# Token table of a routed feed-forward kernel built in two parts, and the chain that finds each tile's expert cut in two around tile 2's rows

### Which function is being tuned?

```python
def _L0_ffn_ref(x, Wg, W1, b1, W2, b2):
    TOP_K = 2
    ...
    S = jax.nn.sigmoid(xt @ Wg)
    G, I = jax.lax.top_k(S, TOP_K)
    h = jax.nn.gelu(jnp.einsum('nd,edf->enf', xt, W1) + b1[:, None, :])
    y = jnp.einsum('enf,efd->end', h, W2) + b2[:, None, :]
    combine = jnp.zeros((N, E), dtype=x.dtype).at[jnp.arange(N)[:, None], I].add(G)
    out = jnp.einsum('ne,end->nd', combine, y)
    return out.reshape(b, l, d)
...
x = x + _L0_conv_ref(_ln_c(x), L0_conv_w1, ...)
t = _to_tokens(x)
t = t + _L0_ffn_ref(_ln_t(t), L0_ffn_Wg, L0_ffn_W1, L0_ffn_b1, L0_ffn_W2, L0_ffn_b2)
```

### What does the change do?

The table is built in two parts. VectorE makes the tile masks of tiles 0 to 3 (128 columns instead of 1280) ahead of the row masks, and those of the other 36 tiles behind them. TensorE multiplies the table of tiles 0 to 3 into one bank, runs 8 filler products where there were 16, and then multiplies the rest of the table into another bank. GpSimd gathers tiles 0 to 3 as soon as the first part is ready, and waits for the rest ahead of tile 4. `places` is cut in two: `owners` makes the mask that the gates need, then VectorE takes the gates of tiles 0 and 1, tile 2's turned rows and its gate, and then does the remaining part of `places`, which finds each tile's expert.

```diff
--- before.py
+++ after.py
@@ -86,6 +86,7 @@
 QUART = 2 * NBLK // 4
 NYB = 4
 RETIRE = range(6, TILES - 6, 6)
+AHEAD = 4
 
 X_ROWS = [(0, 2), (2, 4), (4, 6), (6, 8), (8, 12), (12, 16)]
 TINY = 1e-30
@@ -318,6 +319,7 @@
         hot_done = sem("hot_done")
         gate_read = sem("gate_read")
         table_mm = sem("table_mm")
+        ahead_done = sem("ahead_done")
         table_done = sem("table_done")
         spare_zero = sem("spare_zero")
         g_in = [sem(f"g_in{i}") for i in range(UNROLL)]
@@ -526,7 +528,7 @@
                 scales(b)
 
 
-            pool.wait_ge(table_done, 1)
+            pool.wait_ge(ahead_done, 1)
             pool.wait_ge(spare_set, 32)
             pool.wait_ge(t_out, 16 * B)
             pool.wait_ge(xn_out, 16 * B)
@@ -536,6 +538,8 @@
 
             def gather(i):
                 g = i % UNROLL
+                if i == AHEAD:
+                    pool.wait_ge(table_done, 1)
                 if i >= UNROLL:
                     pool.wait_ge(gate_read, i - (UNROLL - 1))
                 nc.gpsimd.indirect_dma_start(
@@ -686,7 +690,7 @@
                     turned_hi(n + 1)
                 for h in quarters_at(n):
                     if h == 3 * QUARTERS:
-                        act.wait_ge(table_mm, 1)
+                        act.wait_ge(table_mm, 2)
                     split_hi(h)
                 act.wait_ge(bias_in[n % NBIAS], 32 * (n // NBIAS + 1))
                 act.wait_ge(l1_mm, n + 1)
@@ -851,19 +855,25 @@
                               skip_group_check=True)
             m.then_inc(prefix_mm, 1)
 
-            def token_table():
+            def token_table(bank, tiles):
 
                 for k in range(2 * NBLK):
                     if k % QUART == 0:
                         pe.wait_ge(hot_done, k // QUART + 1)
-                    m = pe.matmul(ps[:, 7, 0:TCOL], hot[:, :, k], pay[:, 1, :, k], start=(k == 0), stop=(k == 2 * NBLK - 1))
+                    m = pe.matmul(ps[:, bank, tiles], hot[:, :, k], pay[:, 1, tiles, k], start=(k == 0), stop=(k == 2 * NBLK - 1))
                 m.then_inc(table_mm, 1)
 
-            token_table()
-
-
-            for k in range(16):
-                pe.matmul(ps[:, 3, :], c16[:, C16["ones"]], c16[:, 0:512], start=True, stop=True)
+            token_table(7, slice(0, AHEAD))
+
+
+            def filler(n):
+
+                for _ in range(n):
+                    pe.matmul(ps[:, 3, :], c16[:, C16["ones"]], c16[:, 0:512], start=True, stop=True)
+
+            filler(8)
+            pe.wait_ge(pay_done, 3)
+            token_table(6, slice(AHEAD, TCOL))
             def turn(n):
 
                 g = n % UNROLL
@@ -1338,24 +1348,44 @@
             flat = lambda x: x.rearrange("p a k -> p (a k)")
             link(v.tensor_scalar(place16[:, 0], minus_row, -1.0, None, ALU.mult))
             dve.wait_ge(wide_set, 1)
-            v.tensor_tensor(out=pay[:, 0], in0=tiles_wide, in1=over_tiles(flat(place16[:, 1])),
-                            op=ALU.is_equal).then_inc(pay_done, 1)
+
+            def pay_mask(tiles):
+
+                n = tiles.stop - tiles.start
+                return v.tensor_tensor(out=pay[:, 0, tiles], in0=tiles_wide[:, tiles],
+                                       in1=flat(place16[:, 1]).unsqueeze(1).broadcast_to([P, n, 2 * NBLK]), op=ALU.is_equal)
+
+            def pay_tokens(tiles):
+
+                n = tiles.stop - tiles.start
+                return v.tensor_tensor(out=pay[:, 1, tiles].rearrange("p i (a k) -> p i a k", a=TOP_K),
+                                       in0=pay[:, 0, tiles].rearrange("p i (a k) -> p i a k", a=TOP_K),
+                                       in1=tok16[:, :].unsqueeze(1).unsqueeze(1).broadcast_to([P, n, TOP_K, NBLK]), op=ALU.mult)
+
+            pay_mask(slice(0, AHEAD)).then_inc(pay_done, 1)
             dve.wait_ge(pay_done, 1)
-            v.tensor_tensor(out=pay[:, 1].rearrange("p i (a k) -> p i a k", a=TOP_K),
-                            in0=pay[:, 0].rearrange("p i (a k) -> p i a k", a=TOP_K),
-                            in1=tok16[:, :].unsqueeze(1).unsqueeze(1).broadcast_to([P, TCOL, TOP_K, NBLK]), op=ALU.mult)
+            pay_tokens(slice(0, AHEAD))
             for j in range(4):
                 part_of = slice(j * QUART, (j + 1) * QUART)
                 v.tensor_tensor(out=hot[:, :, part_of], in0=iota_wide,
                                 in1=flat(place16[:, 0])[:, part_of].unsqueeze(1).broadcast_to([P, P, QUART]),
                                 op=ALU.is_equal).then_inc(hot_done, 1)
+            pay_mask(slice(AHEAD, TCOL)).then_inc(pay_done, 1)
+
+            def tokens_of(bank, tiles):
+
+                n = tiles.stop - tiles.start
+                link(v.scalar_tensor_tensor(out=found[:, tiles], in0=ps[:, bank, tiles], scalar=0.0,
+                                            in1=cc("minusrow").broadcast_to([P, n]), op0=ALU.is_lt, op1=ALU.mult))
+                return v.scalar_tensor_tensor(out=idx[:, tiles], in0=ps[:, bank, tiles], scalar=cc("spare"),
+                                              in1=found[:, tiles], op0=ALU.add, op1=ALU.add)
 
             dve.wait_ge(table_mm, 1)
-            link(v.scalar_tensor_tensor(out=found[:, :], in0=ps[:, 7, 0:TCOL], scalar=0.0,
-                                        in1=cc("minusrow").broadcast_to([P, TCOL]), op0=ALU.is_lt, op1=ALU.mult))
-            v.scalar_tensor_tensor(out=idx[:, :], in0=ps[:, 7, 0:TCOL], scalar=cc("spare"), in1=found[:, :],
-                                   op0=ALU.add, op1=ALU.add).then_inc(table_done, 1)
-            def places():
+            tokens_of(7, slice(0, AHEAD)).then_inc(ahead_done, 1)
+            dve.wait_ge(pay_done, 2)
+            pay_tokens(slice(AHEAD, TCOL)).then_inc(pay_done, 1)
+
+            def owners():
 
 
                 tiles = cc("tiles").unsqueeze(2).broadcast_to([P, TCOL, E])
@@ -1370,6 +1400,10 @@
                 link(v.tensor_tensor(out=texpl, in0=tiles, in1=by_tile(at_last), op=ALU.is_equal))
                 link(v.tensor_tensor(out=owner, in0=owner, in1=texpf[:, :, :], op=ALU.subtract))
                 link(v.tensor_tensor(out=owner, in0=owner, in1=texpl, op=ALU.add))
+
+            def places():
+
+                by_tile = lambda x: x.unsqueeze(1).broadcast_to([P, TCOL, E])
                 link(v.tensor_tensor(out=texpl, in0=texpl, in1=by_tile(nth), op=ALU.mult))
                 link(v.tensor_tensor(out=texpf[:, :, :], in0=texpf[:, :, :], in1=texpl, op=ALU.add))
                 link(v.tensor_reduce(out=texpc[:, :], in_=texpf[:, :, :], axis=AX_X, op=ALU.add))
@@ -1385,7 +1419,7 @@
 
             def rows_T(n):
                 dve.wait_ge(xThi_done, n + 1)
-                if n >= 2:
+                if n >= 3:
                     gate_of(n)
                 at = xT[:, n % 2, :]
                 v.tensor_tensor(out=cut(at[:, C:2 * C], n), in0=cut(xT_ps, n), in1=cut(at[:, 0:C], n), op=ALU.subtract).then_inc(xT_done, 1)
@@ -1394,11 +1428,15 @@
                 split_lo(h)
             rows_T(0)
             split_lo(QUARTERS_FIRST - 1)
+            dve.wait_ge(table_mm, 2)
+            tokens_of(6, slice(AHEAD, TCOL)).then_inc(table_done, 1)
             rows_T(1)
-            places()
+            owners()
             for n in range(2):
                 gate_of(n)
             rows_T(2)
+            gate_of(2)
+            places()
 
             def halves(n):
                 s = n % 2
```

### What does the profiler show before the change?

How to read it: one execution, slowest core, us unless ns; L and a number is a source line. 1 busy time by engine, 2 the same in 40 slices (tenths; PEclk the granted TensorE clock), 3 DMA queues, 4 the chain that set the end, 5 groups by cost and what they waited for, 6 DMA issues and landing times.

```text
span 328.0 us, 8710 instructions
## 1 busy us (share of the span) xinstructions
PE 302.8 (92%) x3018; PEld 228.6 (70%) x3018; DVE 246.7 (75%) x669; ACT 182.4 (56%) x522; POOL 163.7 (50%) x165
## 2 busy tenths in 40 slices
PE   7999999999614889999999999999999999999992
PEld 7778634567513387888888888888888888877761
DVE  4998978669898599788888989897865656565541
ACT  4556486616865275666667676767444444445430
POOL 6324922437520625664347575657664545436343
PEclk9999999999955799999999999999999999999998
DMA  7500000002379576878777877884364343424321
GB/s 210 193 3 1 0 2 1 0 32 90 106 262 313 109 247 204 219 194 201 199 191 183 220 188 201 201 222 83 70 99 85 64 83 59 74 58 60 63 34 12
DMA packets 36362, 39.63 MB, mean 121 GB/s; under 512 B 8448, under 2 KB 32992, under 8 KB 36320
## 3 DMA queue, kind: packets, MB, share of 16 engines
q1 hardware_dynamic: 29344, 29.63, 30.3%
q0 software_dynamic: 6976, 9.46, 17.0%
HBM read 29.89 MB, written 9.18 MB: 119 GB/s over the span
## 4 chain that ended last, share of the span: by engine, by line
PE 72%; DMA 11%; DVE 11%; issue 2%; POOLq 1%; ACT 1%; POOL 0%
PE ps L933 16%; DMA out<-xt,idx 9%; PE ps L918 8%; PE ps L922 8%; PE ps L920 8%; PE ps L934 8%; PE ps L778 7%; PE ps L759 3%; PE ps L872 2%; PE ps L787 2%; PE ps L791 2%; PE ps L794 2%; DMA fb<-xn_rows,idx 2%; PE ps L731 1%; PE ps L826 1%
## 5 line engine op out<-in xcount | busy, mean ns | idle before, releaser
L696 ACT ACTIVATE fb<-ps,b1t 128x128 f32<-128x128 f32 (+7 forms) x312 | 82.0, 376 | 83.0 <-issue 80.7
L933 PE MATMUL ps<-wt,fb 128*128 x312 | 117.0, 379 | 0.0
L918 PE MATMUL ps<-fb,wt 128*128 128x128 f16 (+7 forms) x624 | 114.3, 214 | 2.4 <-DVE fb L1391 2.4
L922 PE MATMUL ps<-fb,wt 128*128 128x128 f16 (+7 forms) x624 | 114.3, 214 | 0.0
L920 PE MATMUL ps<-fb,wt 128*128 128x128 f16 (+7 forms) x624 | 114.2, 214 | 0.0
L553 POOL DMA_INDIRECT out<-xt,idx x39 | 66.7, 1711 | 82.8 <-DMA out<-xt,idx 39.6
L934 PE MATMUL ps<-wt,fb 128*128 x312 | 85.0, 272 | 0.0
L918 PEld LDWEIGHTS ps<-fb,wt 128*128 x624 | 61.0, 98 | 32.6 <-issue 2.8
L541 POOL DMA_INDIRECT fb<-xn_rows,idx x39 | 51.0, 1309 | 28.5 <-issue 11.3
L920 PEld LDWEIGHTS ps<-fb,wt 128*128 x624 | 60.4, 98 | 3.3
L922 PEld LDWEIGHTS ps<-fb,wt 128*128 x624 | 60.4, 98 | 0.0
(11 more groups left out here) (208 smaller groups left out, 402.9 us busy)
## 6 DMA issues: line engine op xcount, KB each, us to landing
wt<-w SPq DMA_DIRECT2D x32, 512.0 KB, 3.9
b2t<-b SPq DMA_DIRECT2D x39, 128.0 KB, 3.5
xn_rows<-wt SPq DMA_DIRECT2D x8, 264.0 KB, 3.3
out<-xt SPq DMA_DIRECT2D x8, 256.0 KB, 2.1
xt<-x_tok SPq DMA_DIRECT2D x4, 256.0 KB, 4.5
xt<-x_tok SPq DMA_DIRECT2D x2, 512.0 KB, 7.6
b1t<-params SPq DMA_DIRECT2D x39, 4.0 KB, 2.6
fb<-xn_rows,idx POOLq DMA_INDIRECT x39, 3.8
```

Of the source, the lines that this page charges most:

```text
L696: a = nc.scalar.activation(hid[:, s, f * P:f * P + ROWS[n]], h_ps(s)[:, f * P:f * P + ROWS[n]], ACT.Gelu_apprx_tanh, bias=b1t[:, n % NBIAS ...
L918: pe.matmul(dst, hi, xT[:, s, c * P:c * P + rows], start=(c == 0 and f % 4 == 0), stop=False, skip_group_check=True)
L922: m = pe.matmul(dst, lo, xT[:, s, c * P:c * P + rows], start=False, stop=(c == DC - 1), skip_group_check=True)
L933: pe.matmul(y_ps(s), hhi[:, s, f * P:(f + 1) * P], w, start=(f == 0), stop=False)
```

### How long did it take before?

| what | value |
| --- | --- |
| time, median of 3 runs (lowest to highest) | 329.61 us (329.45 to 334.69) |
| span of the profiled execution, first to last instruction | 328.0 us |
| mean granted TensorE clock, as a share of full speed | 0.966 |
| TensorE matmuls (PE), busy share | 302.8 us, 92% |
| VectorE (DVE), busy share | 246.7 us, 75% |
| ScalarE (ACT), busy share | 182.4 us, 56% |
| GpSimd (POOL), busy share | 163.7 us, 50% |

### What did the forecast say?

From 127 us TensorE hardly waits, so the prediction counted only how much earlier its steady stretch starts: about 1.0 to 1.3 us, taken as 329.6 - 1.2 = 328.4 us, with a range of 327.2 to 329.9 us.

### Faster or slower?

Run time went up by 1.1%.

The changed kernel took 333.77 us (median of 6 runs, 332.08 to 337.84) beside 329.63 for the kernel before (median of 6, 329.40 to 334.69). The ratio is 1.0113, with a 95% interval of 1.0066 to 1.0160: slower by about 1.1%, where 328.4 us had been predicted. Some executions of either kernel fall into a slower state (here those of 334.69 and 337.84 us); the ratios leave these out and so are not the quotients of the medians. The profiled execution took 332.33 us, and its span is 330.5 us beside 328.0.

The account below looks back on a forecast made before the run.

Parts of the forecast that it names:

- strongest rival: TensorE's clock ahead of tile 0: its rise one tile later doubles a 2.9 us first layer, giving 331.3 us; no separate chance.
- The step of the gather: Chain ahead of tile 0: row masks 1.25 us earlier, table another 0.3, minus 0.2 for the gather meeting weight loads.
- these 1.35 us: Start of tile 0 on TensorE: about 1.35 us earlier, through earlier masks, table and first gather.
- tile 2's first layer near 118.3 us: TensorE at tile 2: first layer starts near 118.3 us instead of 120.78, as the rest of VectorE's chain moves behind.
- a slack of 0.45 us ahead of tile 3: Ahead of tile 3: about 0.45 us of slack is used up before the steady stretch, which starts 1.0 to 1.3 us earlier.

### Why was the prediction wrong?

**The main cause: TensorE's clock was at half speed when tile 0 started, and with the chain that finds each tile's expert cut in two nothing absorbed the delay.** The prediction named the clock as its strongest rival, with 331.3 us, but counted it at nothing in its sum and left it outside its range, which ended at 329.9 us. Before, 6.2 us of unbroken long filler products ended right ahead of tile 0's turn (TensorE's transposition of the tile's gathered rows); the clock came to full speed within 110 to 111 us, and tile 0's first layer took 3.17 us to the first GELU. The change halves the filler and puts 32 products of 36 columns behind it, after which TensorE waits 1.6 us for the gather. TensorE in the changed kernel (start, us, what, idle before):

```profile
101.70 2.48 PE L863 MATMUL ps<-wt 128*128 128x4 f16 x32 [6.91 <-DVE wt L1370]
104.04 3.57 PE L872 MATMUL ps<-c 128*128 128x512 f16 x8
107.41 2.65 PE L863 MATMUL ps<-wt 128*128 128x36 f16 x32
111.67 0.69 PE L882 MATMUL ps<-cst,fb 128*128 128x128 f32 x2 [1.61 <-DMA fb<-xn_rows,idx]
```

TensorE's rows are busy without a gap from 101.70 to 110.06 us, and yet the granted clock stays at 0.50 until 116; the first layer takes 4.41 us, the high half of tile 2's turned rows comes 1.17 us later (120.27 beside 119.10), and the steady stretch, which begins with tile 4's turn and in which TensorE hardly waits, starts 1.75 us later (129.36 beside 127.61). With fillers in the gaps from the first table to tile 0 the clock stayed at full speed, the first layer took 3.18 us, and the ratio to the kernel before was 1.0022 (0.9975 to 1.0068) beside 1.0113 (1.0066 to 1.0160). Sixteen fillers alone, without the gaps behind them filled, did not help (1.0131): the clock came up at 107 to 108 us and fell again within 114 to 115.

The price that the rival had for the clock was not what happened either: it let the rise come a whole layer later, for 2.9 us, but in the trace it came in the middle of tile 0's first layer and cost 1.24 us (4.41 - 3.17). That 331.3 is nearer to the measured 333.77 than 328.4 is therefore in part luck.

The Trainium skill says in "TensorE: Matmul & The Clock Gate", Part 1: The HAM clock gate, that half rate is the engine's resting state, that activity releases it, and that the moment varies from run to run of the same kernel. On the first and the last the traces agree: in the kernel before TensorE is idle from 96 to 102 us at a clock of 0.50, and in three variants of the changed kernel with 16 fillers, alike up to there on TensorE, the rise came within 107 to 108 us in two and within 109 to 110 in the third. The release by activity alone this case does not bear out, and the measurement decides: the 8.36 us of busy rows above did not bring the clock up.

**The step of the gather was mis-sized.** The prediction let the masks, the table and the gather start earlier, by 1.25, 0.3 and about 1.55 us; measured are 1.18, 0.37 and 1.62. It then took back 0.2 us for contention. Contention took 1.29: the first gather was in flight for 6.67 us in place of 5.38 and landed at 111.62 beside 111.95. With the bias loads of tiles 1 to 3 held back until tile 0's rows had been turned, it landed 3.3 us after its issue, so it was these loads that the earlier gather ran into, and not the weight loads that the prediction had in mind. The Trainium skill says in "DMA: Bandwidth & Descriptors", Queues, rings and completion order, that each DMA engine takes turns between the queues that have work for it; a gather on GpSimd's queue that slows down beside loads on SyncE's queue is in line with that.

**Tile 0 did not start earlier.** Forecast were 1.35 us; it started at 113.40 beside 113.48. Everything behind it in the prediction rested on these 1.35 us.

**The cut in that chain cost more than was allowed for it.** The prediction expected tile 2's first layer near 118.3 us, and the rest of the chain, 1.75 us, ahead of the hidden halves of tiles 0 and 1 (VectorE's split of the hidden layer into a high and a low part). The halves were to start 0.55 us earlier than before, which is what it left of tile 0's 1.35 us, and a slack of 0.45 us ahead of tile 3 was to make up for part of that, so that the steady stretch came 1.0 to 1.3 us earlier: a net price of 0.05 to 0.35 us for the cut. With the cut alone, in a kernel whose clock and table were those of before, VectorE stood idle for 0.60 us ahead of tile 2's high half with the rest of the chain still to do, and the halves started 0.82 us later, about as the prediction had it. But the steady stretch started 0.74 us later, so the slack gave back 0.08 us and not 0.45. Of the 0.74, 0.13 are a later start of tile 0 in that execution, which leaves 0.61 for the cut. TensorE's idle 1.32 us ahead of tile 2 fell to 0.26, and it waited 0.79 us for the halves and 0.54 us for tile 3's rows instead.

**Sum.** The steady stretch was forecast about 1.15 us earlier and came 1.75 us later. Of these 2.9 us, 1.27 are the start of tile 0 (0.08 us earlier in place of 1.35), 1.24 the first layer of tile 0 at half clock, and 0.4 the cut (0.61 in place of about 0.2).

The losses by the clock and by the cut belong together. From tile 0's first product to tile 4's turn the kernel before takes 14.13 us, and so does the changed kernel with its clock held and its chain uncut; with the cut in the chain each of the two takes 14.74. With the cut, a slower first layer counts in full: 1.24 us more of it gave 1.22 us in the changed kernel (15.96), and 2.47 us more gave 2.44 with the bias loads held back (17.18). Without the cut it does not: in the kernel before with half its filler the layer took 2.65 us longer and the stretch 1.68. There VectorE, busy with the whole chain, took tile 2's turned rows 1.10 us after they were ready (120.20 beside 119.10), which absorbed about the rest. The times say the same: 1.0016 (0.9984 to 1.0048) with that low clock alone, 1.0017 (0.9974 to 1.0060) with the cut alone, 1.0113 with both and the two-part table. No run shows how much the changed kernel would lose with its own 8 fillers and the chain uncut.

Of the 2.5 us between the two spans about 0.8 come behind the last tile's turn, in the chain of scatter-adds to the output. Its pieces (start, us, what) before, and in the changed kernel, where the same landing took 4.09 us in place of 3.19:

```profile
311.48 3.19 DMA out<-xt,idx
```

```profile
309.28 3.42 DMA out<-xt,idx
...
312.97 4.09 DMA out<-xt,idx
```

Whether this tail belongs to the change is open. So is the rest of the distance of the medians, which is 4.14 us where the traced spans differ by 2.5: the changed kernel's slower executions, up to 337.84 us, have no trace. Their mean granted clock is lower (0.956 in those of 334.50 and 336.85 us, 0.960 to 0.963 in the three fastest), but nothing shows where. The two-part table by itself, with the clock held and the chain uncut, came out at a ratio of 1.0000 (0.9958 to 1.0041).

### What carries over to other kernels?

Filler products are part of the schedule: whoever shortens them, or puts short products and a wait behind them, should read the granted clock of the first real stage, since an engine that is busy by its rows can still run at half speed. An earlier issue of a DMA is worth what the queues leave of it; look up what is in flight at the new time before counting the gain. Moving a link of a serial chain behind another consumer pays only if the engine does not then stand idle in front of it with the moved work still to do. And a wait on another engine can hide a delay: before taking such a wait out, ask what it hid, since two steps that each cost next to nothing (here half the filler, 1.0016, and the cut, 1.0017) can cost more together (1.0113, with the two-part table).

### What was not expected of the hardware?

The clock fell back soon. With 8 fillers in the kernel before it had reached full speed within 108 to 109 us, TensorE then waited 2.9 us for the gather, and the clock was at half again within 111 to 112 us. In the changed kernel with 16 fillers it fell within 114 to 115 us, in the middle of tile 0's first layer, behind the second table and two waits of 0.5 and 1.0 us.

Busy rows alone did not bring the clock up. In two traces with 8 fillers and the second table behind them (the changed kernel, and the same with its bias loads held back) TensorE was busy without a gap for over 8 us, and the clock stayed at 0.50 until 116 us or later.

Two executions of one front part differ: the gather of the changed kernel was issued at 104.95 us, and at 104.12 and 105.36 in kernels that are the same up to there. Traces of single executions are therefore best compared by durations and by marks behind the point in question.
